# Two level products per chunk and head become one of 48 columns, in a fused attention and feed-forward layer

**Profile.** How to read it: one execution, slowest core, us unless ns; L and a number is a source line. 1 busy time by engine, 2 the same in 40 slices (tenths; PEclk the granted TensorE clock), 3 DMA queues, 4 the chain that set the end, 5 groups by cost and what they waited for, 6 DMA issues and landing times.

```text
span 727.9 us, 31351 instructions
## 1 busy us (share of the span) xinstructions
PE 619.8 (85%) x14667; PEld 343.1 (47%) x14728; DVE 469.7 (65%) x737; ACT 230.1 (32%) x320; POOL 191.7 (26%) x150
## 2 busy tenths in 40 slices
PE   0798999999994778878779999879899988999887
PEld 0444445444442445545345555535555545555443
DVE  5689889698895738674928918753955881822141
ACT  3636635446332122213121222321222323132250
POOL 1129242152110112112621212350212252111153
PEclk9999999999997999999989999979999998999999
DMA  9543644411314300000711000450100020100012
GB/s 275 181 170 116 223 153 174 145 59 59 144 59 151 142 5 5 5 5 11 275 68 62 5 4 5 148 204 4 62 4 5 4 63 3 62 4 5 4 36 80
DMA packets 33329, 57.95 MB, mean 80 GB/s; under 512 B 4784, under 2 KB 13104, under 8 KB 32176
## 3 DMA queue, kind: packets, MB, share of 16 engines
q1 hardware_dynamic: 29792, 55.65, 21.9%
q10 hardware_dynamic: 3408, 0.31, 0.4%
HBM read 37.07 MB, written 18.87 MB: 77 GB/s over the span
## 4 chain that ended last, share of the span: by engine, by line
PE 68%; DVE 13%; issue 11%; POOL 3%; ACT 2%; DMA 2%; SPq 0%; DVEq 0%; POOLq 0%; ACTq 0%
PE gla L949 18%; PE two L911 16%; PE acc L921 14%; PE gla L899 6%; PE acc L933 6%; PE two L899 4%; PE gla L886 1%; DVE nat L623 1%; DVE st L612 1%; DMA nat<-in_L_attn_x_dram 1%; POOL hid L441 1%; DVE hh L809 1%; PE gla L1001 1%; DVE qblk L770 1%; ACT X L486 1%
## 5 line engine op out<-in xcount | busy, mean ns | idle before, releaser
L469 POOL TENSOR_TENSOR hh<-hid,hh 128x512 f16<-128x512 f32 x64 | 78.2, 1222 | 358.2 <-ACT hh L578 358.2
L911 PE MATMUL two<-X,wup 128*128 128x512 f16 x512 | 127.9, 394 | 7.4 <-issue 6.3
L921 PE MATMUL acc<-wdn,hh 128*128 128x512 bf16 x451 | 110.8, 386 | 11.8 <-issue 11.5
L899 PE MATMUL two<-X,wT 128*128 128x512 f16 x384 | 87.5, 384 | 7.4 <-ACT X L486 4.7
L899 PE MATMUL gla<-X,wT 128*128 128x512 f16 x384 | 89.7, 384 | 3.8 <-ACT set L521 2.2
L578 ACT ACTIVATE hh<-hid 128x512 f16<-128x512 f32 x64 | 40.3, 630 | 158.0 <-PE acc L921 157.9
L571 ACT ACTIVATE hid<-two,bup 128x512 f32<-128x512 f32 x64 | 44.0, 687 | 141.8 <-PE two L911 141.8
L911 PEld LDWEIGHTS two<-X,wup 128*128 128x128 bf16 x512 | 46.5, 100 | 59.9 <-issue 13.3
L921 PEld LDWEIGHTS acc<-wdn,hh 128*128 128x128 f16 x512 | 45.9, 99 | 55.1 <-issue 8.8
L899 PEld LDWEIGHTS two<-X,wT 128*128 128x128 f16 x384 | 37.4, 99 | 53.5 <-ACT X L486 3.9
L441 POOL TENSOR_TENSOR hid<-ynT,qblk 128x1024 f32<-128x1024 f32 x16 | 31.8, 1989 | 106.1 <-DVE qblk L800 106.1
(11 more groups left out here) (126 smaller groups left out, 939.8 us busy)
## 6 DMA issues: line engine op xcount, KB each, us to landing
qkav_far<-set SPq DMA_DIRECT2D x8, 1024.0 KB, 5.0
wT<-qkav_far SPq DMA_DIRECT2D x8, 1024.0 KB, 11.0
nat<-in_L_attn_x_dram SPq DMA_DIRECT2D x8, 512.0 KB, 6.5
ynT<-in_L_ffn_up_kernel_dram SPq DMA_DIRECT2D x8, 512.0 KB, 3.5
ynT<-n_L_ffn_down_kernel_dram SPq DMA_DIRECT2D x8, 512.0 KB, 3.4
set<-qkav_far SPq DMA_DIRECT2D x4, 1024.0 KB, 9.9
nat<-in_L_attn_x_dram SPq DMA_DIRECT2D x16, 256.0 KB, 3.0
out_dram<-nat SPq DMA_DIRECT2D x16, 256.0 KB, 2.9
```

The costliest lines, as they stand in the source:

```text
L469: nc.gpsimd.tensor_tensor(hh[:, n % 2, 1, :], hid[:, n % 2, :], hh[:, n % 2, 0, :], ALU.subtract).then_inc(h_lo, 1)
L899: last = nc.tensor.matmul(proj_bank[m][:], w[:, a, :], X[o % 2][:, b, t, :], start=(t == 0 and (a, b) == (0, 0)), stop=(t == DT - 1 and a ...
L911: last = nc.tensor.matmul(two[f % 2][:], wup[:, t, f * P:(f + 1) * P], X[g % 2][:, b, t, :], start=(t == 0 and b == 0), stop=(t == DT - 1 ...
L921: last = nc.tensor.matmul(acc[j][:], hh[:, f % 2, b, j * P:(j + 1) * P], wdn[:, f, :], start=(f == 0 and b == 0), stop=(f == FT - 1 and b ...
```

**Starting point.**

| what | value |
|---|---|
| time, median of 3 runs | 731.66 us (730.83 to 733.13) |
| profiled execution, its own time | 729.64 us |
| its span in the trace | 727.9 us |
| TensorE matmul busy | 619.8 us, 85% of the span |
| VectorE busy | 469.7 us, 65% |
| ScalarE busy | 230.1 us, 32% |
| GpSimd busy | 191.7 us, 26% |
| granted TensorE clock, mean | 0.965 of full speed |

**Reference program.**

```python
xn = _layernorm(x, axis=-1)
# attention: 16 heads of 32, 2 sequences of 1024
q = (xn @ Wq.T) * 32 ** -0.5;  k = xn @ Wk.T;  v = xn @ Wv.T
g = log_sigmoid(xn @ Wg.T)
def step(S, inp):
    qt, kt, vt, gt = inp
    S = S * exp(gt)[..., None] + kt[..., None] * vt[..., None, :]
    return S, einsum('bhk,bhkv->bhv', qt, S)
o = layernorm(y, gamma, beta) @ Wo.T
# feed-forward, 512 -> 2048 -> 512, weights rounded to four bits in blocks of 32
f = gelu(xn @ up + up_bias) @ down + down_bias
out = x + o + f
```

**Change tried.** The two products of Al become one of 48 columns per chunk and head, with one set of scaled keys (the first 24 of a chunk, each pivoted at the end of its block of 8) and three sets of scaled queries side by side: 24 for the first block's keys, 8 for the third block's and 16 for the second block's. The queries of the second half against the first block get one more factor, the decay over the second block (block1). An Al item is now half a tile, eight chunks of 48 columns, so a tile takes two bank turns where it took one; each is copied out by three masked copies where a tile had two. Al becomes one piece per item, four per half where there were eight, and the rate of pieces per large unit goes from 1.4 to 1.13.

```diff
@@ -57,9 +57,9 @@
 SPILLED = [0, 1, 3]
-PARTS = {"Ad": 2, "Al": 4, "U": 2, "Y": 4}
+PARTS = {"Ad": 2, "Al": 1, "U": 2, "Y": 4}
 HALVES = [(g, hf) for g in range(G) for hf in range(2)]
-FIRST_RATE, RATE = 2, 1.4
+FIRST_RATE, RATE = 2, 1.13
 STATES_GAP, NORM_GAP = 3, 4
@@ -82,7 +82,8 @@
     halves = {("up", n): n for n in range(2)}
     halves |= {("dn", n): n + 2 for n in range(G * FT - 2)}
     def pieces(kind, g, hf):
-        return [(kind, g, dt, p) for dt in (2 * hf, 2 * hf + 1) for p in range(PARTS[kind])]
+        n = 4 if kind == "Al" else 2
+        return [(kind, g, i, p) for i in range(n * hf, n * hf + n) for p in range(PARTS[kind])]
     queue = pieces("Ad", 0, 0)
     for n, (g, hf) in enumerate(HALVES):
@@ -143,6 +144,8 @@
 MAIN = schedule()
 BANK_TURN = [item[:3] for item in MAIN if item[0] in ("Ad", "Al", "U", "Y", "yT", "hT") and item[3] == 0]
 ROUNDS = G * DT
+LEVEL_COLS = 24 + 8 + 16
+MASK_COLS = C + LEVEL_COLS
 SMALL_TO_INTEGER = 128.0 + 2.0 ** -12
@@ -205,10 +208,12 @@
         suf = sb("suf", [P, 2 * TG], F32)
         Qd = sb("Qd", [P, 2, TG], F32)
         Kd = sb("Kd", [P, 2, TG], F32)
-        Q8 = sb("Q8", [P, 2, TG // 2], F32)
-        Q16 = sb("Q16", [P, 2, TG // 2], F32)
-        K8_16 = sb("K8_16", [P, DT, TG], F32)
-        K8, K16 = K8_16[:, 0:2, :], K8_16[:, 2:4, :]
+        levels = sb("levels", [P, 2 * TG + 2 * NCH * LEVEL_COLS], F32)
+        Kl = levels[:, 0:2 * TG].rearrange("p (a n) -> p a n", a=2)
+        Ql = levels[:, 2 * TG:].rearrange("p (a n) -> p a n", a=2)
+        block1 = sb("block1", [P, 2 * NCH, 1], F32)
+        wo_stage = levels[:, 0:DT * D].rearrange("p (t d) -> p t d", t=DT)
+        msk_stage = levels[:, DT * D:DT * D + MASK_COLS]
         KT = sb("KT", [P, 2, TG], F32)
         hid = sb("hid", [P, 2, TG], F32)
         hh = sb("hh", [P, 2, 2, TG], F16)
...
@@ -682,18 +687,27 @@
                 chain.mark(nc.vector.tensor_tensor(qd[:, :, 0:4], qd[:, :, 0:4], qv[:, :, 0:4], ALU.mult))
                 nc.vector.tensor_tensor(kd[:, :, 4:8], kd[:, :, 4:8], kv[:, :, 4:8], ALU.mult).then_inc(qk_d, 1)
-            def level(g, hf, c, Ql, Kl):
-
-                if c == 8 and (g or hf):
-                    dve.wait_ge(a_l, 4 * g + 2 * hf)
-                n = 2 * TG // (2 * c)
+            def levels_of_8(g, hf):
+
+                if g or hf:
+                    dve.wait_ge(a_l, 8 * g + 4 * hf)
                 pre, k, q = sets[g % 2][:, 0], sets[g % 2][:, 1], sets[g % 2][:, 2]
-                p, s = blocks(of(pre, hf), 2 * c), blocks(suf[:], 2 * c)
-                qv, kv = blocks(of(q, hf), 2 * c), blocks(of(k, hf), 2 * c)
-                ql = Ql[:].rearrange("p a (n c) -> p (a n) c", c=c)
-                kl = blocks(Kl.rearrange("p a b -> p (a b)"), 2 * c)
-                chain.mark(nc.vector.tensor_tensor(ql, qv[:, :, c:2 * c], p[:, :, c:2 * c], ALU.mult))
-                nc.vector.tensor_tensor(kl[:, :, 0:c], kv[:, :, 0:c], s[:, :, 0:c], ALU.mult).then_inc(qk_l, 1)
+                kl = blocks(Kl.rearrange("p a n -> p (a n)"), C)
+                ql = Ql.rearrange("p a (c h w) -> p (a c) h w", h=2, w=24)
+                p16, q16 = (of(t, hf).rearrange("p (c h w) -> p c h w", h=2, w=16) for t in (pre, q))
+                chain.mark(nc.vector.tensor_tensor(kl[:, :, 0:24], blocks(of(k, hf), C)[:, :, 0:24], blocks(suf[:], C)[:, :, 0:24],
+                                                   ALU.mult))
+                chain.mark(nc.vector.tensor_tensor(ql[:, :, :, 0:8], q16[:, :, :, 8:16], p16[:, :, :, 8:16], ALU.mult))
+                link(nc.vector.tensor_copy(block1[:], blocks(of(pre, hf), C)[:, :, 15:16]))
+
+            def levels_of_16(g, hf):
+
+                pre, q = sets[g % 2][:, 0], sets[g % 2][:, 2]
+                ql = Ql.rearrange("p a (c h w) -> p (a c) h w", h=2, w=24)
+                link(nc.vector.tensor_tensor(ql[:, :, 1, 8:24], blocks(of(q, hf), C)[:, :, 16:32], blocks(of(pre, hf), C)[:, :, 16:32],
+                                             ALU.mult))
+                nc.vector.tensor_tensor(ql[:, :, 0, 8:24], ql[:, :, 1, 8:24], block1[:].to_broadcast([P, 2 * NCH, 16]),
+                                        ALU.mult).then_inc(qk_l, 1)
             def whole_chunk(g, hf):
@@ -710,9 +724,9 @@
                 double(pre, hf, 4)
                 if g == 0 and hf == 0:
                     dve.wait_ge(zeros, 3)
-                level(g, hf, 8, Q8, K8)
+                levels_of_8(g, hf)
                 double(pre, hf, 8)
-                level(g, hf, 16, Q16, K16)
+                levels_of_16(g, hf)
                 double(pre, hf, 16)
                 whole_chunk(g, hf)
@@ -722,17 +736,21 @@
                 nc.vector.copy_predicated(A[:, dt, :, :], msk[:, 0:32].unsqueeze(1).to_broadcast([P, NCH, C]),
                                           bank_of("Ad", g, dt)[:].rearrange("p (c t) -> p c t", t=C)).then_inc(a_d_out, 1)
-            def weights_out_levels(g, dt):
-
-                wait_apart(dve, (a_l, 4 * g + dt + 1), (a_d_out, 4 * g + dt + 1))
-                src = bank_of("Al", g, dt)
-                to = A[:, dt, :, :].rearrange("p c (h u e) -> p c h u e", h=2, u=2)[:, :, :, 1, :]
-                chain.mark(nc.vector.copy_predicated(
-                    to, msk[:, 32:48].rearrange("p (h e) -> p h e", h=2).unsqueeze(1).to_broadcast([P, NCH, 2, 8]),
-                    src[:, 0:TG // 2].rearrange("p (c h e) -> p c h e", h=2, e=8)))
+            def weights_out_levels(g, i):
+
+                dt, chunks = i // 2, slice(i % 2 * (NCH // 2), (i % 2 + 1) * (NCH // 2))
+                wait_apart(dve, (a_l, 8 * g + i + 1), (a_d_out, 4 * g + dt + 1))
+                src = bank_of("Al", g, i)[:, 0:NCH // 2 * LEVEL_COLS].rearrange("p (c w) -> p c w", w=LEVEL_COLS)
+
+                def move(t, w, n):
+                    return nc.vector.copy_predicated(
+                        A[:, dt, chunks, t:C], msk[:, C + w:C + w + n].unsqueeze(1).to_broadcast([P, NCH // 2, n]), src[:, :, w:w + n])
+
+                chain.mark(move(8, 0, 24))
                 wait_apart(dve, (dve_step, chain.now()))
-                nc.vector.copy_predicated(A[:, dt, :, 16:32], msk[:, 48:64].unsqueeze(1).to_broadcast([P, NCH, 16]),
-                                          src[:, TG // 2:TG].rearrange("p (c t) -> p c t", t=16)).then_inc(a_l_out, 1)
+                chain.mark(move(24, 24, 8))
+                wait_apart(dve, (dve_step, chain.now()))
+                move(16, 32, 16).then_inc(a_l_out, 1)
             def states(g, hf):
...
@@ -940,7 +958,9 @@
                 kind, g, i = BANK_TURN[n - 2]
                 if kind == "hT":
                     return [(hl_out, 4 * (G + g) + i + 1)]
-                return [({"Ad": a_d_out, "Al": a_l_out, "U": u_out, "Y": y_out, "yT": y_nat}[kind], 4 * g + i + 1)]
+                if kind == "Al":
+                    return [(a_l_out, 8 * g + i + 1)]
+                return [({"Ad": a_d_out, "U": u_out, "Y": y_out, "yT": y_nat}[kind], 4 * g + i + 1)]
             def tiles(dst, lhsT, rhs, start=True, stop=True):
@@ -962,16 +982,14 @@
                 if whole("Ad", part):
                     last.then_inc(a_d, 1)
-            def weights_levels(g, dt, part):
-                l, bank = dt % 2, bank_of("Al", g, dt)
-                if part == 0:
-                    wait_apart(pe, *turn("Al", g, dt), (qk_l, 4 * g + 2 * (dt // 2) + 2))
-                for c in chunks_of("Al", part):
-                    r, h = slice(C * c, C * (c + 1)), slice(16 * c, 16 * (c + 1))
-                    tiles(bank[:, h], K8[:, l, r], Q8[:, l, h])
-                    last = tiles(bank[:, TG // 2 + 16 * c:TG // 2 + 16 * (c + 1)], K16[:, l, r], Q16[:, l, h])
-                if whole("Al", part):
-                    last.then_inc(a_l, 1)
+            def weights_levels(g, i):
+                dt, bank = i // 2, bank_of("Al", g, i)
+                wait_apart(pe, *turn("Al", g, i), (qk_l, 2 * g + dt // 2 + 1))
+                for n in range(NCH // 2):
+                    c = i % 2 * (NCH // 2) + n
+                    last = tiles(bank[:, n * LEVEL_COLS:(n + 1) * LEVEL_COLS], Kl[:, dt % 2, C * c:C * (c + 1)],
+                                 Ql[:, dt % 2, LEVEL_COLS * c:LEVEL_COLS * (c + 1)])
+                last.then_inc(a_l, 1)
             def chunk_states(g, dt, part):
                 if part == 0:
@@ -985,7 +1003,7 @@
             def outputs(g, dt, part):
                 if part == 0:
-                    wait_apart(pe, *turn("Y", g, dt), (a_l_out, 4 * g + dt + 1), (s_ok, 2 * g + dt // 2 + 1))
+                    wait_apart(pe, *turn("Y", g, dt), (a_l_out, 8 * g + 2 * dt + 2), (s_ok, 2 * g + dt // 2 + 1))
                 for c in chunks_of("Y", part):
                     r = slice(C * c, C * (c + 1))
                     dst = bank_of("Y", g, dt)[:, r]
...
@@ -1084,12 +1102,10 @@
 def constants():
     s = np.arange(P)[:, None] % C
-    t, u = np.arange(C)[None, :], np.arange(16)[None, :]
```

(23 more changed lines are left out.)

**Effect.** Change in run time: +2.1%.

The changed kernel took 746.39 us (median of 4 runs, 746.13 to 750.15) beside 732.39 us for the kernel before (median of 4 runs: the three named above and one more of 735.67 us): a ratio of 1.0211, with a 95% interval of 1.0174 to 1.0249. It is slower by 2.1%, about 15 us; the ratio is taken over the runs, and the two medians lie 14.0 us apart. The profiled execution took 746.38 us, and its span is 744.4 us.

The account below looks back on a forecast made before the run. TensorE, issuing in order, was to wait at the third level piece for VectorE's late copy; about 20 us less work against about 28 us extra standing was written as 5 us slower: 737 us, range 716 to 751.

Parts of the forecast that it names:

- TensorE issues two pieces and then stands for 9 to 10 us: Level products: TensorE issues two pieces and about two large units, some 5 us, then stands 9 to 10 us, before 4.6.
- Extra standing of about 28 us in seven halves: TensorE before level pieces: 5 to 7 us more in three halves with a normalisation, 2 to 4 in four others.
- 18 to 23 us less TensorE work: Level products on TensorE: 4096 records, about 47 us, become 2048 of 48 columns, 24 to 29 us.
- forecast price of 11.5 to 14 ns per record of 48 columns: TensorE's level products: cost of one 48-column record, extrapolated from about 11.5 ns at 16 and 32 columns.
- 20 us more on VectorE, only partly in its idle time: VectorE: one more multiply per half group and six shorter copies per tile instead of two, some 2.5 us per half.
- The sum: Whole kernel: about 20 us less work against about 28 us extra standing, written as 5 us slower, 737 us.
- The lower rate: TensorE's order: pieces left after the copy come at 1.13 per large unit; no size given.

**Why the forecast of "slower" held, and what its sum left out.**

The forecast was 737 us (716 to 751), slower as the likeliest; the kernel took 746.39 us, 2.1% more than before. The mechanism was right; the time lay 9 us above the forecast, mainly because one term, VectorE's added work, had no price.

**The main cause.** Level weights of half a tile now fill a bank of PSUM, the memory that TensorE writes its products to, and two banks are used in turn. So TensorE, which issues in order, can't go beyond the second level piece until VectorE has copied the first one out; and VectorE has the next half's decays and operands, and in three halves a normalisation, ahead of that copy. TensorE's idle time just before level products went from 12.6 to 59.1 us. With one bank turn per tile put back (the products overlap in the bank, so most level weights are lost), and all else of the change kept, the kernel took 725.8 us, 0.985 of the kernel before instead of 1.021. The extra turn alone, put into the kernel before, made it 2.6% slower. Moving the decays and operands behind the copies, with the extra turn kept, gave 0.997 and cut the idle time to 18.0 us.

**TensorE issues two pieces and then stands for 9 to 10 us.** Right: in the half that the forecast was worked out on, the third piece waited for 9.19 us and started as soon as the first three copies were done.

**Extra standing of about 28 us in seven halves.** The total came out: TensorE was without a matmul for 28.9 us more over the main stage. It is a difference, as in the forecast, which set 9 to 10 us of standing against 4.6 us before: just before the level products the idle time grew by 46.5 us, and 17.6 us of standing elsewhere went away, 9.9 us of it before the transposes of the normalised attention output. That it came so near is in part luck, for the forecast was worked out on one half alone: there the third piece waited for 9.2 us, and in the other two halves with a normalisation ahead for 16.9 and 11.4 us. Not all of the wait is from the bank turn: with VectorE's additions left out it fell from 59.1 to 51.1 us.

**18 to 23 us less TensorE work.** Mis-sized in the changed kernel: the level products fell from 46.8 to 33.6 us, 13.2 us. The forecast price of 11.5 to 14 ns per record of 48 columns nearly held where TensorE stood less (with one bank turn per tile 29.6 us, or 14.5 ns); behind the waits it did not: a piece of 64 records took 1.50 us at a granted clock of 0.50, the level of 1.2 GHz, after TensorE had stood for 16.89 us, and 0.88 us at full clock four microseconds later. In five of the seven halves the third piece took 1.50 us. The standing thus cost twice.

**20 us more on VectorE, only partly in its idle time.** Its size was right (the copies of level weights took 14.6 us more and the new multiply 4.8 us), and the step failed in that the sum gave it no price. Left out of the change, these additions returned 1.6 points of ratio, about 12 us; left out together with the extra bank turn, 1.5 points. (Both kernels leave out some 17 us of copies, a little more than the change added.) VectorE was idle for over 40% of the stage, but its chain is serial from half to half, and TensorE waits for it with one bank turn too, then at the chunk states: without the additions the waits there and before the level products fell from 33.6 to 27.5 us. Where the rest of the 11 us lies was not traced.

**The sum.** The forecast took 20 from 28 and wrote 5 us, where its own terms give 8. The runs give these steps, in points of the time before (one is 7.3 us): with neither the extra turn nor VectorE's additions the kernel took 0.970, or -3.0 points (22 us); with the additions 0.985, or +1.5 (11 us); with the turn as well 1.021, or +3.6 (26 us). As steps from run to run they add up to the +2.1 measured (15 us) by themselves; each is good to 0.4 to 0.7 of a point, and in the other order the turn has 3.5 and the additions 1.6. So the saving and the turn are worth about what the forecast had for its work and its standing, 20 and 28 us, and the 11 us of VectorE's chain are the term that it lacked. The 22 us are not the products alone (their time fell by 17.0 us in that kernel, from 46.8 to 29.8); what fewer pieces at the lower rate and the copies left out gave was not separated.

**The lower rate** of pieces per large unit. The forecast named it beside the wait, without a price. It helped the change: with the old rate of 1.4 put back, the changed kernel took 773.9 us, 1.052 of the kernel before, because 34 large units were then left behind the chain's last output products instead of 14 (13 in the kernel before). Which rate would be best is not settled.

The Trainium skill, page TensorEngine Tiling (Array Packing), section PSUM Bottleneck, says that tiling speeds up TensorE but not the emptying of PSUM, so the copies may become the limit. The traces agree in that TensorE came to stand for the copies (59.1 us) as its products became 13.2 us cheaper; but the copies themselves took only 28.4 us of the stage (13.8 before), and what made TensorE stand was the work ahead of them.

**What to carry to other kernels.**

Before products are merged into wider ones, count how many of them fit a bank and which engine empties it: halving what a bank holds halves the work that TensorE can issue before it needs a copy, and that can cost more (26 us here) than everything else that the merging saves (22 us). Read what stands ahead of that copy in the copying engine's own order; here moving the other work behind it was worth 2.4%, which only brought the kernel back to the time before (0.997). And price every addition to a serial chain on another engine, also where that engine is idle 40% of the time.

**What the runs showed of the hardware that was not expected.**

Small products hardly care for their width at 32x32 tiles: a piece of 64 records took 0.73 us from first to last at 16 columns and 0.88 us at 48, both at a granted clock of 1.00, so three times the columns cost a fifth more.

VectorE's small two-operand operations took up to some four times as long when they began beside a running GpSimd operation. This is the changed kernel's timeline, VectorE and GpSimd (POOL), where the recurrence of the states meets GpSimd operations:

```profile
381.40 0.29 DVE L762 TENSOR_TENSOR Stmp<-S,wT 128x128 f32<-128x128 f32 x1
381.51 1.20 POOL L474 TENSOR_TENSOR hh<-hid,hh 128x512 f16<-128x512 f32 x1 [3.88 <-ACT hh L583]
381.73 1.13 DVE L763 TENSOR_TENSOR S<-S,Stmp 128x128 f32<-128x128 f32 x1
382.67 3.87 POOL L482 TENSOR_TENSOR nat<-nat,row 128x512 f32<-128x512 f32 x3
382.89 1.25 DVE L762 TENSOR_TENSOR Stmp<-S,wT 128x128 f32<-128x128 f32 x1
384.17 1.24 DVE L763 TENSOR_TENSOR S<-S,Stmp 128x128 f32<-128x128 f32 x1
```

The first operation, which began before GpSimd's, took 0.29 us; those that began while GpSimd ran took 1.13 to 1.25 us. Over the main stage of the changed kernel the recurrence has 128 such operations: 18 began while a GpSimd operation ran and took 0.75 to 1.27 us, and the 110 others took 0.29 us each; in the kernel before only 3 began so. Over the main stage these operations took 52.1 us after the change (25.9, 15.0 and 11.2) and 40.0 us before (19.5, 10.3 and 10.2), although nothing of them was changed: the change moved them in time against GpSimd's work. What these 12 us cost the kernel was not tried by itself. The Trainium skill, page GPSIMD Engine Reference, section Key points, says that GpSimd shares its SBUF interfaces with VectorE and contends with instructions that have two SBUF inputs; these have two, and the trace agrees.
